# Gathering a graph's edges in chunks of 127 instead of 128

## What was changed

`EC`, the edges in a chunk, goes from 128 to 127. All that touches a chunk works on partitions 0 to 126: the gather, the one-hot matrix and the matmuls (127 rows contracted instead of 128). A layer then has 335 chunks instead of 333; `CREST`, the chunks in the last group, goes from 13 to 15. The edge lists are loaded in rows of 127 numbers (508 bytes) into rows of 128.

```diff
-EC = 128
+EC = 127
 NCH = -(-E // EC)
 CFULL = E // EC
 CLAST = E - CFULL * EC
...
-                eng.dma_start(edge_i[:, a, 0:ROWS - 1, :],
+                eng.dma_start(edge_i[:, a, 0:ROWS - 1, 0:EC],
                               lst[0:full].rearrange("(j p e) -> p j e", p=P, e=EC)).then_inc(edges_in[a], 16)
...
                         eng.wait_ge(chunk_mm, MM_CREDIT + L * NCH + GC * g + j - GR + 1)
                         eng.sem_inc(passed, 1)
-                        eng.indirect_dma_start(out=gath[s], out_offset=None, in_=table[L][:, :],
+                        eng.indirect_dma_start(out=gath[s][0:EC, :], out_offset=None, in_=table[L][:, :],
                                                in_offset=bass.IndirectOffsetOnAxis(
-                                                   ap=idx_slot[:, j:j + 1], axis=0)).then_inc(gathered[s], 16)
+                                                   ap=idx_slot[0:EC, j:j + 1], axis=0)).then_inc(gathered[s], 16)
...
-                eng.activation(idx_slot[:, half * GR:half * GR + cols], idx[:, bass.ds(c0, cols)],
+                eng.activation(idx_slot[0:EC, half * GR:half * GR + cols], idx[0:EC, bass.ds(c0, cols)],
                                ACT.Copy).then_inc(idx_ready, 1)
...
                         for h in range(KT):
-                            ins = eng.matmul(pchunk[j % SR][:, h * SC:(h + 1) * SC], gath[s][:, h * P:(h + 1) * P],
-                                             onehot[j % SR], start=True, stop=True)
+                            ins = eng.matmul(pchunk[j % SR][:, h * SC:(h + 1) * SC], gath[s][0:EC, h * P:(h + 1) * P],
+                                             onehot[j % SR][0:EC, :], start=True, stop=True)
...
-                        eng.tensor_scalar(onehot[j % SR], pattern[:, :], keyT[:, bass.ds(GC * g + j, 1)], None,
+                        eng.tensor_scalar(onehot[j % SR][0:EC, :], pattern[0:EC, :], keyT[0:EC, bass.ds(GC * g + j, 1)], None,
                                           ALU.is_equal).then_inc(onehot_ready, 1)
```

More of the change, by code:

```diff
@@ L357, in _ @@
             for a, lst in enumerate(lists):
-                eng.dma_start(edge_i[0:CTAIL - 1, a, ROWS - 1, :],
+                eng.dma_start(edge_i[0:CTAIL - 1, a, ROWS - 1, 0:EC],
                               lst[full:CFULL * EC].rearrange("(p e) -> p e", e=EC)).then_inc(edges_in[a], 16)
                 if a == 0:
-                    eng.dma_start(edge_i[CTAIL - 1:CTAIL, a, ROWS - 1, :],
+                    eng.dma_start(edge_i[CTAIL - 1:CTAIL, a, ROWS - 1, 0:EC],
                                   lst[E - EC:E].rearrange("(p e) -> p e", p=1)).then_inc(edges_in[a], 16)
@@ L478, in _ @@
                 eng.wait_ge(edges_in[a], 48)
-                eng.tensor_copy(edge_f[:, a, :, :], edge_i[:, a, :, :]).then_inc(lists_f, 1)
+                eng.tensor_copy(edge_f[:, a, :, 0:EC], edge_i[:, a, :, 0:EC]).then_inc(lists_f, 1)
             eng.wait_ge(base_ready, 1)
@@ L482, in _ @@
             for j in range(ROWS):
-                eng.tensor_scalar(edge_f[:, 0, j, :], edge_f[:, 0, j, :], emin[:, j:j + 1], float(R),
+                eng.tensor_scalar(edge_f[:, 0, j, 0:EC], edge_f[:, 0, j, 0:EC], emin[:, j:j + 1], float(R),
                                   ALU.subtract, ALU.mult).then_inc(keys, 1)
             eng.wait_ge(keys, ROWS)
-            eng.tensor_tensor(edge_f[:, 1, :, :], edge_f[:, 1, :, :], edge_f[:, 0, :, :],
+            eng.tensor_tensor(edge_f[:, 1, :, 0:EC], edge_f[:, 1, :, 0:EC], edge_f[:, 0, :, 0:EC],
                               ALU.add).then_inc(rows_ready, 1)
@@ L518, in chunk @@
                         eng.wait_ge(gen_mm[s], PASSES * c + 1)
-                        eng.tensor_copy(idx_slot[:, 0:1], idx[:, bass.ds(c0 + c, 1)]).then_inc(gen_idx, 1)
+                        eng.tensor_copy(idx_slot[0:EC, 0:1], idx[0:EC, bass.ds(c0 + c, 1)]).then_inc(gen_idx, 1)
                         eng.wait_ge(gen_idx, L * NCH + c0 + c + 1)
                         eng.sem_inc(passed, 1)
-                        eng.indirect_dma_start(out=gath[0], out_offset=None, in_=table[L][:, :],
+                        eng.indirect_dma_start(out=gath[0][0:EC, :], out_offset=None, in_=table[L][:, :],
                                                in_offset=bass.IndirectOffsetOnAxis(
-                                                   ap=idx_slot[:, 0:1], axis=0)).then_inc(gen_in, 16)
+                                                   ap=idx_slot[0:EC, 0:1], axis=0)).then_inc(gen_in, 16)
                     general(eng, L, chunk)
@@ L708, in _ @@
                     eng.wait_ge(turned_out, n - SR + 1)
-                eng.transpose(pchunk[n % SR][:, 0:m], edge_f[0:m, a + 1, j, :], ident[0:m, 0:m]).then_inc(rows_turned, 1)
+                eng.transpose(pchunk[n % SR][0:EC, 0:m], edge_f[0:m, a + 1, j, 0:EC], ident[0:m, 0:m]).then_inc(rows_turned, 1)
             for j in range(ROWS):
@@ L811, in chunk @@
                             for h in range(KT):
-                                ins = eng.matmul(pchunk[0][:, h * SC:(h + 1) * SC], gath[0][:, h * P:(h + 1) * P],
-                                                 onehot[0], start=True, stop=True)
+                                ins = eng.matmul(pchunk[0][:, h * SC:(h + 1) * SC], gath[0][0:EC, h * P:(h + 1) * P],
+                                                 onehot[0][0:EC, :], start=True, stop=True)
                             ins.then_inc(gen_mm[s], 1)
@@ L912, in bases @@
                 eng.wait_ge(lists_f, 1)
-                eng.tensor_reduce(emin, edge_f[:, 0, :, :], AX.X, ALU.min).then_inc(pro, 1)
+                eng.tensor_reduce(emin, edge_f[:, 0, :, 0:EC], AX.X, ALU.min).then_inc(pro, 1)
                 count[0] += 1
-                step(eng.tensor_reduce(emax, edge_f[:, 0, :, :], AX.X, ALU.max))
+                step(eng.tensor_reduce(emax, edge_f[:, 0, :, 0:EC], AX.X, ALU.max))
                 eng.sem_inc(base_ready, 1)
@@ L971, in _ @@
                 to = keyT if a == 0 else idx
-                ins = eng.tensor_copy(to[:, j * P:j * P + m], pchunk[n % SR][:, 0:m]).then_inc(turned_out, 1)
+                ins = eng.tensor_copy(to[0:EC, j * P:j * P + m], pchunk[n % SR][0:EC, 0:m]).then_inc(turned_out, 1)
             eng.wait_ge(rows_turned, len(blocks) + 2)
@@ L1081, in chunk @@
                         eng.sem_inc(passed_v, 1)
-                        eng.tensor_copy(key_now, keyT[:, bass.ds(c0 + c, 1)]).then_inc(gen_key[s], 1)
+                        eng.tensor_copy(key_now[0:EC, :], keyT[0:EC, bass.ds(c0 + c, 1)]).then_inc(gen_key[s], 1)
                         eng.tensor_copy(base_now, base_row[0:1, bass.ds(c0 + c, 1)]).then_inc(gen_win[s], 1)
@@ L1090, in chunk @@
                             base = eng.value_load(base_now, min_val=0, max_val=BASE_MAX)
-                            eng.tensor_scalar(onehot[0], pattern[:, :], key_now, None,
+                            eng.tensor_scalar(onehot[0][0:EC, :], pattern[0:EC, :], key_now[0:EC, :], None,
                                               ALU.is_equal).then_inc(gen_hot[s], 1)
@@ L1097, in chunk @@
                                 "p (h r n) -> p h r n", h=KT, r=R), ALU.add).then_inc(gen_add[s], 1)
-                            eng.tensor_scalar(key_now, key_now, float(WIN * R), None,
+                            eng.tensor_scalar(key_now[0:EC, :], key_now[0:EC, :], float(WIN * R), None,
                                               ALU.subtract).then_inc(gen_key[s], 1)
```

## What the kernel has to compute

```python
N, D, R, E = 2500, 256, 8, 42500
def _rgcn_layer(x, W, self_w, b, src, dst, edge_type, num_nodes):
    xW = jnp.einsum('ni,rio->rno', x, W)
    msg = xW[edge_type, src]
    agg = jax.ops.segment_sum(msg, dst, num_segments=num_nodes)
    return agg + x @ self_w + b

h = relu(_rgcn_layer(layernorm(x), W1, self_w1, b1, ...))
x = x + _rgcn_layer(h, W2, self_w2, b2, ...)
# then: mean over the nodes -> router -> top 2 of 8 experts,
# y = sum_e w_e * (gelu(layernorm(x) @ W1_e + b1_e) @ W2_e + b2_e)
# x = x + layernorm(y + layernorm(x)) * gamma + beta
```

## Where the time went without the edit

| | |
|---|---|
| time, median (2 runs) | 1071.21 us (1071.0 to 1071.42) |
| span of the profiled execution | 1075.4 us |
| PE (matmul) busy | 883.7 us, 82% |
| PEld (weight load) busy | 709.1 us, 66% |
| GpSimd (POOL) busy | 700.7 us, 65% |
| VectorE (DVE) busy | 567.5 us, 53% |
| ScalarE (ACT) busy | 267.7 us, 25% |
| DMA moved | 113.49 MB, mean 106 GB/s |

### Its profile

The page is one execution under the profiler, slowest core; times in us unless marked ns, Lnnn a source line. Parts: engine busy times, 40 slices in busy tenths (PEclk is TensorE's granted clock), DMA queues, the critical chain, the costliest instruction groups (busy, mean ns, idle before and its releaser), DMA issues.

```text
span 1075.4 us, 20758 instructions
## 1 busy us (share of the span) xinstructions
PE 883.7 (82%) x5041; PEld 709.1 (66%) x5041; DVE 567.5 (53%) x2004; ACT 267.7 (25%) x491; POOL 700.7 (65%) x754
## 2 busy tenths in 40 slices
PE   0049998999998998995898889989888999559994
PEld 0047766777766776874787768777667777326774
DVE  1624444444444444431556566566566665559875
ACT  2301222212212212130123223223223211155530
POOL 0267777777777777754777777777777777335530
PEclk9995999998999999996589999999999999769997
DMA  3263434334434334435344343343443443020011
GB/s 114 77 193 108 117 115 122 116 115 123 115 114 124 114 115 123 115 95 163 106 115 120 114 123 116 115 123 116 114 125 113 117 123 108 11 89 1 20 38 38
DMA packets 58778, 113.49 MB, mean 106 GB/s; under 512 B 11759, under 2 KB 37434, under 8 KB 58746
## 3 DMA queue, kind: packets, MB, share of 16 engines
q0 software_dynamic: 31968, 87.34, 28.2%
q1 hardware_dynamic: 25018, 24.00, 7.1%
q10 hardware_dynamic: 1760, 1.79, 0.5%
HBM read 105.40 MB, written 7.68 MB: 105 GB/s over the span
## 4 chain that ended last, share of the span: by engine, by line
PE 56%; DMA 22%; issue 9%; DVE 8%; POOL 2%; DVEq 2%; SPq 1%; ACT 0%; POOLq 0%; ACTq 0%
PE pchunk L769 25%; PE plin L746 18%; DMA ring<-h,idx_slot 9%; DMA ring<-lnx,idx_slot 8%; PE pchunk L848 4%; DVE agg L1043 3%; PE plin L741 3%; DMA bulk<-in_x 2%; POOL ring L498 2%; DMA lnx<-bulk 1%; PE plin L737 1%; PE pmisc L865 1%; PE ptr L865 1%; PE pxf L865 1%; PE plin L865 1%
## 5 line engine op out<-in xcount | busy, mean ns | idle before, releaser
L769 PEld LDWEIGHTS pchunk<-ring 128*128 128x128 f32 x2664 | 408.7, 208 | 220.3 <-issue 118.8
L769 PE MATMUL pchunk<-ring 128*128 128x96 f32 x2664 | 445.8, 296 | 109.3 <-DMA ring<-lnx,idx_slot 38.4
L1043 DVE TENSOR_TENSOR agg<-agg,pchunk 128x192 f32 x666 | 235.7, 354 | 368.6 <-PE pchunk L769 365.3
L498 POOL DMA_INDIRECT ring<-lnx,idx_slot x333 | 315.3, 947 | 121.3 <-issue 72.3
L498 POOL DMA_INDIRECT ring<-h,idx_slot x333 | 315.2, 946 | 119.0 <-issue 70.8
L746 PE MATMUL plin<-bulk,stage 128*125 128x256 f32 x1280 | 379.7, 398 | 0.0
L1025 DVE TENSOR_SCALAR ring<-pattern,keyT 128x96 f32<-128x96 f32 x666 | 194.9, 293 | 57.4 <-issue 57.4
L746 PEld LDWEIGHTS plin<-bulk,stage 128*125 128x125 f32 x1280 | 209.3, 195 | 9.5
L606 ACT ACTIVATE idx_slot<-idx 128x8 int32 (+1 forms) x84 | 17.2, 207 | 440.9 <-PE pchunk L769 436.7
L542 POOL TENSOR_TENSOR agg<-ring,agg 128x500 f16<-128x500 f32 x40 | 49.2, 1240 | 52.5 <-ACT agg L692 50.0
L580 ACT ACTIVATE stage<-agg 128x1000 f32 (+1 forms) x80 | 78.3, 1030 | 0.0
(11 more groups left out here) (141 smaller groups left out, 473.6 us busy)
## 6 DMA issues: line engine op xcount, KB each, us to landing
ring<-lnx,idx_slot POOLq DMA_INDIRECT x333
ring<-h,idx_slot POOLq DMA_INDIRECT x333
bulk<-in_L_gnn_W SPq DMA_DIRECT2D x2, 2048.0 KB
bulk<-lnx SPq DMA_DIRECT2D x20, 125.0 KB
h<-bulk SPq DMA_DIRECT2D x20, 125.0 KB
bulk<-h SPq DMA_DIRECT2D x20, 125.0 KB
bulk<-in_x SPq DMA_DIRECT2D x20, 125.0 KB
out_rows<-agg SPq DMA_DIRECT2D x20, 125.0 KB
```

Source lines behind the costliest of these rows:

```text
L498: eng.indirect_dma_start(out=gath[s], out_offset=None, in_=table[L][:, :], in_offset=bass.IndirectOffsetOnAxis(ap=idx_slot[:, j:j + 1], ax ...
L769: ins = eng.matmul(pchunk[j % SR][:, h * SC:(h + 1) * SC], gath[s][:, h * P:(h + 1) * P], onehot[j % SR], start=True, stop=True)
L1043: eng.tensor_tensor(to, to, pchunk[j % SR][:, 0:KT * SC].rearrange("p (h r n) -> p h r n", h=KT, r=R), ALU.add).then_inc(chunk_add, 1)
```

## Measured

The edit cost 101.9% of the run time.

The changed kernel took 2161.36 us (2 runs, 2159.86 to 2162.85) against 1071.21 us: a ratio of 2.0189, 95% interval 2.0151 to 2.0227. It is slower by 1090 us.

The account below looks back on a forecast made before the run. GpSimd's issue of gathers was taken to set the pace, with TensorE close behind. The sum was 1071.2 + 5.0 for two more gathers per layer, rounded up to 1077 us; range 1072 to 1205.

Parts of the forecast that it names:

- GpSimd's issues set the pace: Both layers' gathers: one starts each 1.251 us, 0.95 the issue and 0.30 between issues, whatever TensorE does.
- The step that failed: Gather issue on GpSimd: 127 rows taken to cost what 128 do, 0.95 us.
- The likeliest case: Whole kernel: issue cost unchanged, two more gathers per layer add 5.0 us, giving 1077 us.
- The rival that named the right fork: Gather transfers: 127 rows on one engine, slot held 11.5 us, gather each 1.44 us, about 1203 us; chance 0.45.
- The term for two more chunks: End of each layer, on the path through the gathers: two more gathers, 2 x 2 x 1.251 = 5.0 us.

## Review

### Why the prediction was wrong

**The cause.** A gather of 127 rows costs GpSimd 2.549 us to issue where one of 128 rows costs 0.946, and GpSimd's issues pace both graph layers. With the gather alone put back to 128 rows (the last row is fetched and never read), and all else of the change kept, the kernel took 1070.6 us against 1070.5 for the kernel before; with the gather and its chunk's matmuls alone cut to 127 rows in the kernel before it took 2149.5. Of the loss, 664 x (2.854 - 1.251) = 1064 us are the longer gaps between gathers, 4 x 2.854 = 11 us four more gaps, and 11 us more lie between the layers, where the last gather lands 10.2 us after its issue began instead of 2.7.

**Why the issue is long.** As the packets show, the rows go in equal shares to as many of the 16 engines as divide their number: 16 for 128 and 112 rows, 14 for 126, 5 for 125, one for 127. And each engine without rows gets as many descriptors (entries in its list of transfers) of 4 bytes as the busiest has rows. The issue follows that number: 0.93 us at 7 per engine (112 rows), 0.96 at 8 (128), 0.99 at 9 (126), 1.20 at 25 (125), 1.29 at 31 (124), 1.66 at 61 (122), 2.54 at 127, about 13.5 ns for each. All of these were measured in one kernel that used a different row count in each buffer slot. With rows of half the bytes the issue of 127 rows stayed at 2.548 us, so it isn't the data.

**What bounds the kernel.** That GpSimd's issues set the pace, with one each 1.251 us, was right. It is also why the loss is so large: no slack stood between the issue and the end.

**The step that failed.** The likeliest case took the issue of 127 rows to cost what 128 do. It is 2.69 times that. The reasoning was by work: one row less can't cost more. But the count of rows alone isn't what is issued: 128 rows are 16 x 8 descriptors with data, 127 are 16 x 127, of which 127 carry data. This single term, 1.60 us each 670 times, is 1074 of the 1084 us by which the forecast of 1077 us missed.

**The rival that named the right fork.** The prediction gave 0.45 to the case that all rows go to one engine, and it is what happened. Its landing, 0.95 + 2.7 + 6.85 = 10.5 us, was near the measured 10.2, but by luck. The 2.7 us to landing are counted from the issue's start, so they hold the issue already: in the kernel before a gather is issued at 102.36 us, and its 2.73 us run from there. And the issue was 1.6 us longer than taken, the rows' transfer shorter (some 5.3 us instead of 7.3). Without the double count the rival's own terms give 10.6 us for a slot, a gather each 1.32 us and some 1120 us in all. The rival was priced as a slot held longer, 1.44 us for a gather and 1203 us in all, with the issue left at 0.95 us. The slots were never the limit: at 2.85 us for an issue, four of eight are in flight. With half the bytes per row the landing fell from 10.2 to 7.6 us and the kernel took 2158 us all the same. The range up to 1205 us was built on the wrong limit: it held a longer transfer and not a longer issue.

The Trainium skill, page "DMA: Bandwidth & Descriptors", section "Why a DMA increments its semaphore by 16 and not by 1", says that the count of engines is the largest up to 16 that divides the slowest dimension of both sides, with 127 partitions on one. For these gathers the trace agrees: one remainder packet of 3072 bytes per gather of 127 rows, and, with the eight row counts in one kernel, 1760 packets of 1024 bytes where this split gives 1760. The same section's exception, that some direct copies from GpSimd spread 127 partitions over all 16 engines, isn't what this indirect one does.

**The term for two more chunks.** 5.0 us were forecast, and the kernel with 335 gathers of 128 rows differs from the one before by a ratio of 0.9992 (0.9966 to 1.0017), so at most by 1.8 us. The gathers do take it: in the profiled executions the last one starts at 915.2 us instead of 909.2. What lies behind the last gather is shorter, 154.6 us instead of 166.2: in the profile before, a subtraction on VectorE is held for about 7.8 us beside GpSimd's bias adds, and TensorE waits for it; in the other it isn't held. But that profile of the kernel before is 6.7 us longer than its median execution, and the changed kernel, with the same 15 chunks in its last group, holds the subtraction for 6.2 us too. So why the medians agree stays open.

**TensorE's clock.** In the changed kernel it was granted 0.76 of full speed between 165 and 185 us, where the kernel before had 1.00, and 0.50 (its lower level, 1.2 GHz) between 1200 and 1220 us, with TensorE idle between chunks in both. That doesn't make the loss: the gap between issues is 2.549 + 0.30 us with the clock at 0.76 in the first layer and at 0.50 in the second, and before 498 of the 670 chunks TensorE was ready and waited for a gather's data.

### What to carry to other kernels

Between 96 and 128 rows, the cost of issuing a gather was set by how its row count divides, not by the count: before a row count is changed, write it as engines times rows each. Here the issue of 126 rows took 0.02 us longer than that of 128 in the same kernel, and that of 127 rows 1.58 us. Where a count is awkward, pad it to a multiple of 16 with a valid index whose row nobody reads: from 127 to 128 rows that was free here. And when a transfer is suspected of becoming slower, price the issue as well as the landing; if the issuing engine is what paces the stage, an added microsecond there is paid once per transfer, whatever the buffers hide.

### What the runs showed of the hardware

- An indirect DMA on fewer than 16 engines gives the others filler: 480 packets, 7,620 bytes, beside 32 packets of data and 16 of 4 bytes, for each gather of 127 rows.
- The issue of a gather holds VectorE, but not from its start. The one-hot (a `tensor_scalar`, off the path here) took 264 ns in the median beside issues of 0.95 us, and 1501 ns beside issues of 2.55 us, both between 300 and 460 us. In the changed kernel one that began at 499.20 us, 0.60 us into an issue, ended at 501.17, just behind the issue that ran to 501.15; one that began 0.49 us into the issue of 510.02 us took 0.27 us. Over the whole trace, all 156 that began in the first 0.45 us of an issue took at most 0.27 us, and of 349 that began 0.55 to 2.2 us into one 348 ended just behind it.

```profile
498.60 2.55 POOL L498 DMA_INDIRECT ring<-lnx,idx_slot  x1 [0.30 <-issue]
499.20 1.97 DVE L1025 TENSOR_SCALAR ring<-pattern,keyT 127x96 f32<-127x96 f32 x1
...
510.51 0.27 DVE L1025 TENSOR_SCALAR ring<-pattern,keyT 127x96 f32<-127x96 f32 x1
```

- VectorE's subtraction of two SBUF operands was held for 7.8 us by a run of GpSimd's additions in the kernel before. The Trainium skill, page "SBUF — State Buffer", section "Who interferes with whom", has a VectorE instruction with two SBUF inputs contend with a GpSimd instruction that reads SBUF. The rows agree that the two meet: the subtraction takes 0.28 us in the median, and this one, begun at 914.22 us, ended just behind the last of the adds, which was over at 921.9 us. How long it lasts differs: with 335 gathers of 128 rows the same subtraction began at 918.02 us amid the same adds and took 0.82 us, about one add (0.70 us).
